# A two-layer graph convolution on one core: where the row sums stand, and which tiles share bytes

**Profiler page.** How to read it: one execution, slowest core, us unless ns; L and a number is a source line. 1 busy time by engine, 2 the same in 40 slices (tenths; PEclk the granted TensorE clock), 3 DMA queues, 4 the chain that set the end, 5 groups by cost and what they waited for, 6 DMA issues and landing times.

```text
span 762.0 us, 9953 instructions
## 1 busy us (share of the span) xinstructions
PE 717.1 (94%) x2864; PEld 545.8 (72%) x2864; DVE 536.0 (70%) x1280; ACT 331.2 (43%) x657; POOL 286.3 (38%) x325
## 2 busy tenths in 40 slices
PE   5399899998999989999899989999899998999995
PEld 4285788767886678867788578885788767886784
DVE  5938678675876858758777587766678686875625
ACT  3416166152751436533472525716166152652431
POOL 0111654215731256304643055421554225630444
PEclk9789999999999999999999999999999999999998
DMA  9833454143542514435413535223354243401001
GB/s 309 195 110 111 83 111 137 62 129 60 111 138 83 152 40 83 138 114 134 91 43 118 162 83 110 83 110 110 83 110 138 76 124 61 97 29 55 2 0 56
DMA packets 90868, 76.96 MB, mean 101 GB/s; under 512 B 71521, under 2 KB 72161, under 8 KB 90849
## 3 DMA queue, kind: packets, MB, share of 16 engines
q1 hardware_dynamic: 90848, 76.73, 37.2%
HBM read 51.52 MB, written 8.42 MB: 79 GB/s over the span
## 4 chain that ended last, share of the span: by engine, by line
PE 68%; DVE 15%; issue 6%; POOL 5%; ACT 3%; DMA 2%; DVEq 0%; SPq 0%; POOLq 0%; ACTq 0%
PE bank L698 16%; PE bank L776 16%; PE bank L691 14%; PE bank L747 11%; PE bank L787 10%; POOL feat L375 4%; DVE feat L410 2%; PE bank L767 2%; DVE junk L582 2%; DVE whole L607 2%; DVE junk L419 1%; DVE resid L643 1%; DVE sqsum L555 1%; DVE meansq L587 1%; DVE H L401 1%
## 5 line engine op out<-in xcount | busy, mean ns | idle before, releaser
L776 PE MATMUL bank<-feat,H 128*128 128x512 f32 x512 | 130.9, 414 | 14.8 <-POOL feat L375 14.8
L698 PE MATMUL bank<-HT,mid 128*128 128x512 f32 x512 | 120.5, 396 | 12.3 <-DVE whole L463 12.3
L776 PEld LDWEIGHTS bank<-feat,H 128*128 128x128 f32 x512 | 101.2, 199 | 41.5 <-POOL feat L375 20.0
L698 PEld LDWEIGHTS bank<-HT,mid 128*128 128x128 f32 x512 | 97.9, 191 | 33.4 <-issue 13.0
L787 PE MATMUL bank<-mid,HT 128*128 128x512 f32 x512 | 117.3, 389 | 0.0
L767 PE MATMUL bank<-w,hidT 128*128 128x257 f32 x512 | 113.9, 379 | 0.0
L747 PE MATMUL bank<-vT,w 128*128 128x512 f32 x256 | 111.3, 592 | 0.0
L787 PEld LDWEIGHTS bank<-mid,HT 128*128 128x128 f32 x512 | 96.1, 188 | 19.9
L463 DVE SCALAR_TENSOR_TENSOR whole<-bank,binv,scaled_lo 128x256 f32<-128x256 f32 x128 | 61.4, 480 | 68.1 <-ACT scaled_lo L310 44.9
L767 PEld LDWEIGHTS bank<-w,hidT 128*128 128x128 f32 x512 | 97.0, 189 | 14.9
L691 PE MATMUL bank<-feat,H 128*128 128x512 f32 x448 | 103.6, 391 | 1.3 <-DVE feat L410 1.2
(11 more groups left out here) (61 smaller groups left out, 772.5 us busy)
## 6 DMA issues: line engine op xcount, KB each, us to landing
adj_sb<-in_adj SPq DMA_DIRECT2D x64, 512.0 KB, 5.5
x_sb<-in_x SPq DMA_DIRECT2D x32, 256.0 KB, 4.0
out<-resid SPq DMA_DIRECT2D x32, 256.0 KB, 2.7
row<-in_adj SPq DMA_DIRECT2D x8, 512.0 KB, 3.6
row<-degrees SPq DMA_DIRECT2D x8, 512.0 KB, 4.5
HT<-H SPq DMA_TRANSPOSE x64, 4.2
w<-in_w2t SPq DMA_DIRECT2D x1, 512.0 KB, 3.8
w<-in_w1t SPq DMA_DIRECT2D x1, 512.0 KB, 4.7
```

Of the source, the lines that this page charges most:

```text
L698: mm = nc.tensor.matmul(banks[g][:, :], mid[:, k, part * D + b * P:part * D + (b + 1) * P], HT[:, k, h * BANK:(h + 1) * BANK], start=(k == ...
L776: mm = nc.tensor.matmul(banks[P_BANK[j]][:, :], H[:, k, j * P:(j + 1) * P], feat[:, k, :], start=(k == 0), stop=(k == K - 1))
```

**Starting point.**

- time, median of 3 runs (lowest to highest): 763.3 us (762.7 to 763.98)
- the profiled execution's own time: 763.75 us
- its span: 762.0 us
- mean granted TensorE clock, share of full speed: 0.976
- busy: TensorE / weight load: 717.1 / 545.8 us
- busy: VectorE / ScalarE / GpSimd: 536.0 / 331.2 / 286.3 us
- chain that ended last: TensorE / VectorE / issue / GpSimd: 68% / 15% / 6% / 5%
- p matmuls (L776), busy, idle before them: 130.9 us, 14.8 us
- s matmuls (L787), busy, idle before them: 117.3 us, 0.0 us
- v matmuls (L698), busy, idle before them: 120.5 us, 12.3 us
- u matmuls of graphs 1 to 7 (L691), busy, idle before them: 103.6 us, 1.3 us
- row sums (L419), 64 of them, busy: 82.0 us
- `dinv` spread from DRAM, issue to landing, median: 4.5 us

**Computes.**

```python
def hypergraph_conv(x, adj, W, b):
    N, C, _ = adj.shape
    H = (adj != 0).astype(x.dtype)
    w = adj.reshape(N, -1)[:, :C]                  # first row of adj
    xw = jnp.einsum('ncd,hd->nch', x, W)
    Dn = jnp.einsum('nce,ne->nc', H, w)            # the row sums
    Dn = jnp.where(Dn > 0, 1.0 / Dn, 0.0)          # dinv
    Be = H.sum(axis=1)
    Be = jnp.where(Be > 0, 1.0 / Be, 0.0)          # binv
    m = Be[:, :, None] * jnp.einsum('nce,nch->neh', H, xw)
    out = Dn[:, :, None] * jnp.einsum('nce,neh->nch', H, m)
    return out + b

h = jax.nn.relu(hypergraph_conv(x, adj, W1, b1))   # 256 -> 512
h = layer_norm(h, gamma, beta)
y = hypergraph_conv(h, adj, W2, b2)                # 512 -> 256
out = _layernorm(x + (y + x), axis=-1)
```

**Modification.** The row sums of the next graph leave the q stage: four go between the squares' sums in z, two ahead of p's combines and two among them; in the first graph they go between u's combines. `set_h16` moves ahead: four of its eight to the stores of v, two to the squares, two into q. vT, the squares and their sums now share the bytes of `feat`, hidT those of `mid`, and HT16 stands alone, so the transposes of the next graph are issued earlier, between the loads of `adj`. The weights row, the spread `dinv`, the diagonal and the beta columns have buffers of their own. `dinv` is written to DRAM in the order of the columns, and the store of v reads it without a stride. The first four blocks of p and s take steps of 4, 2 and 2. The casts of the next graph's H and x, which stood among the s blocks, lead s. The core of the diff:

```diff
         resid = sb("resid", [P, K, D])
+        feat_bytes = nc.sbuf_base
         feat = sb("feat", [P, K, 2 * D], F32R)
+        vT = nc.alloc_sbuf_tensor_at("vT", [P, DB, C], F32, offset=feat_bytes)
+        square = nc.alloc_sbuf_tensor_at("square", [P, 2, BANK], F32, offset=feat_bytes + 8192)
+        sqsum = nc.alloc_sbuf_tensor_at("sqsum", [P, CH, BANK], F32, offset=feat_bytes + 12288)
+        mid_bytes = nc.sbuf_base
         mid = sb("mid", [P, K, 2 * D], F32R)
+        hidT = nc.alloc_sbuf_tensor_at("hidT", [P, HB, C], F32, offset=mid_bytes)
         H16 = sb("H16", [P, K, C], BF16)
-        shared = nc.sbuf_base
         HT16 = sb("HT16", [P, K, C], BF16)
-        vT = nc.alloc_sbuf_tensor_at("vT", [P, DB, C], F32, offset=shared)
-        square = nc.alloc_sbuf_tensor_at("square", [P, 2, BANK], F32, offset=shared + 8192)
-        sqsum = nc.alloc_sbuf_tensor_at("sqsum", [P, CH, BANK], F32, offset=shared + 12288)
-        hidT = sb("hidT", [P, HB, C])
         w1 = sb("w1", [P, DB, DH])
...
-        row = sb("row", [P, C])
+        w_row = sb("w_row", [P, C])
+        dinv_row = sb("dinv_row", [P, C])
         junk = sb("junk", [P, C])
+        diagonal = sb("diagonal", [P, KH, P])
+        beta_cols = sb("beta_cols", [P, HB, P])
         b2_row = sb("b2_row", [P, D])
...
-        beta_cols = hidT[:, 0, 0:HB * P].rearrange("p (b m) -> p b m", b=HB)
-        dinv_cols = row[:].rearrange("q (p k) -> q k p", k=K)
         adj_in = [sem(f"adj_in{i}") for i in range(SLOTS)]
...
         EARLY = K - 2
-        P_ORDER = ([(j, range(EARLY)) for j in range(4)] + [(j, range(EARLY, K)) for j in range(4)]
-                   + [(j, range(K)) for j in range(4, K)])
+        P_ORDER = ([(j, range(4)) for j in range(4)] + [(j, range(4, EARLY)) for j in range(4)]
+                   + [(j, range(EARLY, K)) for j in range(4)] + [(j, range(K)) for j in range(4, K)])
...
             def load_weights_row(n):
-                sp.dma_start(row[:], adj[n, 0, :].partition_broadcast(P)).then_inc(w_in, 16)
+                sp.dma_start(w_row[:], adj[n, 0, :].partition_broadcast(P)).then_inc(w_in, 16)
...
                 sp.wait_ge(dinv_set, n + 1)
-                sp.dma_start(degrees.rearrange("(p k) -> p k", k=K), dinv[:]).then_inc(degrees_out, 16)
+                sp.dma_start(degrees.rearrange("(k p) -> p k", p=P), dinv[:],
+                             allow_slow_non_contiguous=True).then_inc(degrees_out, 16)
                 sp.wait_ge(degrees_out, 16 * (n + 1))
-                sp.dma_start(row[:], degrees.partition_broadcast(P)).then_inc(dinv_in, 16)
+                sp.dma_start(dinv_row[:], degrees.partition_broadcast(P)).then_inc(dinv_in, 16)
...
             def graph(n, first, last):
-                spread_dinv(n)
-                if not last:
+                if not last:
+                    if first:
+                        sp.wait_ge(h16_set, K)
                     for k in range(SLOTS):
                         load_adj(n + 1, k)
+                spread_dinv(n)
+                if not last:
+                    load_weights_row(n + 1)
                 if not first:
...
                 if not last:
-                    sp.wait_ge(v_set, (n + 1) * G)
-                    load_weights_row(n + 1)
-                    for k in range(SLOTS, K - 1):
+                    for k in range(SLOTS, K):
                         sp.wait_ge(h16_set, (n + 1) * K + k - SLOTS + 1)
                         load_adj(n + 1, k)
-                    sp.wait_ge(sum_lo, (n + 1) * CH)
-                    load_adj(n + 1, K - 1)
-                    for k in range(SLOTS):
-                        transpose_h(k)
+                        transpose_h(k - SLOTS)
                     for i in range(PAIRS):
...
                 if not last:
-                    odd_h(n + 1, 1)
-                    odd_h(n + 1, 3)
-                    odd_h(n + 1, 5)
+                    for i in range(PAIRS):
+                        x_high(n + 1, i)
+                        odd_h(n + 1, 2 * i + 1)
                 for j in range(K):
...
                                          scale=dinv[:, j:j + 1]).then_inc(s_scaled, 1)
-                    if not last:
-                        if j == 0:
-                            odd_h(n + 1, 7)
-                        elif j <= PAIRS:
-                            x_high(n + 1, j - 1)
...
                     dve.wait_ge(dsum_set, n * K + k)
-                nc.vector.tensor_tensor_reduce(out=junk[:], in0=H16[:, k, :], in1=row[:],
+                nc.vector.tensor_tensor_reduce(out=junk[:], in0=H16[:, k, :], in1=w_row[:],
                                                scale=1.0, scalar=0.0, op0=ALU.mult, op1=ALU.add,
...
                     x_low(0, k // 2)
-            for k in range(K):
-                row_sum(0, k)
-            degree_inverse(0)
             def output_stats(n, j):
...
                         set_b(j + 2)
+                    if first:
+                        row_sum(0, j)
...
                     dve.wait_ge(v_done, n * G + g + 1)
-                    nc.vector.tensor_tensor(
-                        vT[:, b, h * BANK:(h + 1) * BANK].rearrange("q (k p) -> q k p", p=P),
-                        banks[g][:, :].rearrange("q (k p) -> q k p", p=P),
-                        dinv_cols[:, h * KH:(h + 1) * KH, :], ALU.mult).then_inc(v_set, 1)
+                    nc.vector.tensor_tensor(vT[:, b, h * BANK:(h + 1) * BANK], banks[g][:, :],
+                                            dinv_row[:, h * BANK:(h + 1) * BANK], ALU.mult).then_inc(v_set, 1)
                 if first:
+                    degree_inverse(0)
                     dve.wait_ge(weights_in, 80)
...
                         output_pair(n - 1, i, n)
+                if not last:
+                    set_h16(n + 1, 0)
+                    set_h16(n + 1, 1)
+                if not first:
                     store_v(2)
+                if not last:
+                    set_h16(n + 1, 2)
+                    set_h16(n + 1, 3)
+                if not first:
                     store_v(3)
...
+                if not last:
+                    row_sum(n + 1, 0)
                 add_square(0, 1)
                 if not last:
-                    set_h16(n + 1, 0)
+                    row_sum(n + 1, 1)
                 add_square(0, 2)
                 if not last:
-                    set_h16(n + 1, 1)
+                    row_sum(n + 1, 2)
                 add_square(0, 3)
-                if not last:
-                    set_h16(n + 1, 2)
                 if not first:
...
                 residual(0)
+                if not last:
+                    set_h16(n + 1, 4)
                 add_square(1, 1)
                 if not last:
-                    set_h16(n + 1, 3)
+                    row_sum(n + 1, 3)
                 add_square(1, 2)
+                if not last:
+                    set_h16(n + 1, 5)
                 residual(1)
...
                         i = j % KH
-                        nc.vector.scalar_tensor_tensor(junk[:, i * P:(i + 1) * P],
+                        nc.vector.scalar_tensor_tensor(diagonal[:, i, :],
                                                        banks[SUM_BANK[h]][:, i * P:(i + 1) * P], 1.0 / DH,
...
                 node_sums(0)
...
                         node_sums(1)
-                    if not last:
-                        if i == 0:
-                            dve.wait_ge(sumsq_set, n * K + KH)
-                        elif i == 1:
-                            dve.wait_ge(sumsq_set, n * K + K)
-                        row_sum(n + 1, i)
+                    if not last and i < 2:
+                        set_h16(n + 1, 6 + i)
                     store_q(2 * i)
...
                 dve.wait_ge(q_lo, n * K + K)
+                if not last:
+                    row_sum(n + 1, 4)
+                    row_sum(n + 1, 5)
                 for j in range(K):
...
                     combine(j, p_scaled, p_whole, banks[P_BANK[j]])
-                    if not last:
-                        if j < K - SLOTS:
-                            set_h16(n + 1, SLOTS + j)
-                        else:
-                            row_sum(n + 1, j)
+                    if not last and 4 <= j < 6:
+                        row_sum(n + 1, j + 2)
                 if not last:
                     dve.wait_ge(p_done, n * K + K)
-                    even_h(n + 1, 0)
-                    even_h(n + 1, 2)
-                    even_h(n + 1, 4)
+                    for i in range(PAIRS):
+                        even_h(n + 1, 2 * i)
+                        x_low(n + 1, i)
                 for j in range(K):
...
                                                    add_lo[:, j % 2, :], ALU.mult, ALU.add).then_inc(s_set, 1)
-                    if not last:
-                        if j == 0:
-                            even_h(n + 1, 6)
-                        elif 2 <= j < 2 + PAIRS:
```

(11 more changed lines are left out.)

**Effect.** Faster: a run takes 2.5% less time than it did.

The changed kernel took 743.78 us (median of 4 runs, 743.45 to 745.68), the kernel before 763.42 us beside it (762.7 to 763.98). The ratio is 0.9748, with a 95% interval from 0.973 to 0.9767: 19.6 us less. The profiled execution took 745.68 us, with a span of 743.9 us and a mean granted clock of 0.98.

What follows compares the result with a forecast made beforehand. TensorE bounds the kernel, waiting only where other engines feed it late. 763.3 - 18 + 7 + 3 gave 755 us; as some of the 7 us may not come, the forecast was 753 us, from 745 to 760 us.

Steps and rivals of the forecast that it cites:

- 18 us gained in p: p matmuls in seven graphs: without row sums in q, the wait for GpSimd's low halves and stretched matmuls go, 16 to 20 us.
- 7 us lost ahead of q: Split of the first half's squares, held about 1 us by a row sum, starts q late in seven graphs: 5 to 8 us.
- 3 us lost in the first graph: Eight row sums between the combines put the degree inverse near 50 us; z starts about 3 us later than 57.82 us.
- The casts ahead of s: Casts moved ahead of s should cost nothing, since u waited only 1.2 us in all.
- the 2.5 us: Low halves for p: rounds about 1 us shorter for each middle pair land the last pair some 2.5 us earlier.
- The rival of a slower kernel: GpSimd's low halves stay at 2.46 us for another reason than row sums: about 773 us; chance of slower 0.07.

**Why the prediction was right or wrong.**

The forecast was 753 us, within 745 to 760 us, by a sum (755 us) of 18 us gained in p, 7 us lost ahead of q and 3 us lost in the first graph. The kernel got faster, but to 743.8 us, outside the range. The direction held, and so did the mechanism of the gain. The steps that failed: the 18 us left out the clock that falls behind TensorE's waits, about 8 us of the 26.7 us gained in p; the 7 us, for a GpSimd that is held beside a row sum, did not come; and 3.4 us were won in s and u, where nothing was forecast. The 3 us in the first graph were 12.1 us, which took back part of this. In the profiled executions 26.7 + 3.4 - 12.1 is 18.0 us.

**Main cause: p no longer waits for GpSimd's low halves.** Before, TensorE waited 14.8 us for them, since a row sum on VectorE ran while GpSimd made a pair of low halves, and the pair took 2.46 us; without one it takes 1.42 us, and the wait is gone. With four row sums put back into q the pair took 2.47 us again, p waited about 1.4 us in each of seven graphs and took 17.2 us more in all, and the kernel took 761.4 us. That this is nearly the old time is chance: against the kernel before, p still took 9.5 us less and s and u 3.4 us less, and the first graph lost 11.7 us up to p. The new order of blocks works on the same wait from the other side, as it puts 16 matmuls instead of four ahead of the third pair: in the kernel before, that line alone gave 745.8 us, 2 us from the whole change, with GpSimd as slow as ever. With the old order put back into the changed kernel, p waited again and the kernel took 751.4 us. The two gains don't add, since each takes most of the same wait. Alone, either leaves p at 15.8 to 16.0 us in a graph; together they bring it to 14.7 us, with no wait at all.

The Trainium skill, "SBUF — State Buffer", section "Who interferes with whom", says that a VectorE instruction with two inputs in SBUF contends with a GpSimd instruction that reads SBUF, and that the order of issue decides which one blocks. The trace agrees on both: a row sum reads H and the weights row; where it began ahead of the second low half, GpSimd stood still for about 1 us, and where GpSimd's split began 0.05 us earlier, the row sum took 2.31 us instead of 1.22 us.

**The gain in p, forecast as 16 to 20 us, was 26.7 us.** Added up over seven graphs, p took 129.7 us before and 103.0 us after. The forecast counted the waits (14.8 us) and a little stretching around them (1 to 5 us remain for that). It left out the clock: behind those waits p ran at a mean granted clock of 0.91 in five of seven graphs, and took 18.9 to 19.2 us there against 17.4 us in the two at 1.00, after waits nearly as long. That is 1.5 to 1.8 us each time, close to 8 us. Without them the gain is 18.7 us, inside the forecast. After, the clock is 1.00 in every p, and so it is with the order alone changed, whose waits last at most 0.55 us. The busy time of p, 130.9 us against 117.3 us for s with as many matmuls of the same shape, had pointed to it on the page; the forecast read it only as stretched matmuls.

**The casts ahead of s were forecast to cost nothing and won a little.** s and u together took 29.50 us in a graph before and 29.01 us after: 0.49 us in each of seven graphs, 3.4 us. With the 26.7 us this makes the 30.1 us by which the seven periods got shorter. u no longer waits for the last cast, 0.2 us in each of six graphs before; that the rest comes from the casts too is argued and not shown, as no run changed the casts alone. Nor did one undo the new sharing of bytes by itself.

**The 7 us that a row sum beside the split of the squares was to cost did not come.** The forecast took it that GpSimd is the one that is held where the two overlap, for about 1 us, so that q starts late. This step failed: the split began 0.05 us ahead of the row sum and kept its time (1.271 us on average, 1.273 us before), VectorE's row sum took 2.31 us instead of 1.22 us in each of the seven graphs, and q's matmuls began on time. The trace before had shown who is held there: a comparison begun 0.04 us behind the split took 1.78 us instead of 0.69 us, and the split 1.27 us.

The row sums in z were not free all the same. VectorE now does a row sum and a comparison among the second half's squares, instead of one comparison, and the first pair of low halves begins 5.77 us ahead of p instead of 6.82 us. So the last pair lands 1.5 us earlier, seen from p, and not the 2.5 us that the forecast took from the shorter rounds alone. With the new order of blocks this cost nothing: p has no wait. Only in one run, with `dinv` written as before, did the split of the first graph take 2.94 us with a row sum beside it; there VectorE had begun first, with a sum of squares, and TensorE waited 1.6 us.

**The 3 us in the first graph were 12.1 us.** The forecast saw that the inverse degrees come late, near 50 us, but put no price on the write of `dinv` in single values. That write takes 10.86 us from issue to the next step in the first graph, where 3.6 us had been enough before, and 8.3 us instead of 1.4 us in a later one; there it is hidden behind u and v. In the first graph the row sums between u's combines put it at 51.1 us, z waited 6.1 us for it, and then ran 17.0 us at a granted clock of 0.82 instead of 14.0 us. With the write in runs of eight values put back alone, the step took 1.41 us, the wait was gone, z took 14.0 us, and the kernel 737.6 us. The first graph still lost 3.6 us then, near the 3 us of the forecast, but that is chance: z began 1.9 us later because v did, not for `dinv`, and the rest is mainly the 1.6 us that TensorE waited for the split behind z.

The Trainium skill, "DMA: Bandwidth & Descriptors", section "Why small descriptors are slow (HBM only)", says that each packet carries a fixed overhead and each DMA operation a fixed amount of descriptor metadata. This case agrees in direction: the queue moved 98,016 packets instead of 90,848, which is 8 graphs times 896, the difference between 1,024 single values and 128 runs; with the runs back it was 90,848 again. Which of the page's two mechanisms takes the time, no run here shows.

The rival of a slower kernel, that the low halves would stay at 2.46 us for another reason than the row sums, is refuted by the 1.42 us after, and by the 2.47 us with four row sums back in q.

**What to carry to other kernels.**

When TensorE waits for a stream of small pieces, there are two ways out, making the pieces come sooner and taking more work that needs only the early ones; test each alone, because their gains overlap: here one line alone came within 2 us of the whole change. Count what a wait costs behind itself too: compare the busy time and the granted clock of that stage with a stage of the same matmuls that didn't wait. And price each change of layout in a small transfer by its number of pieces: 4 KB took several times longer once it went out value by value.

**What the runs showed of the hardware that was not expected.**

Two waits of 0.84 and 1.23 us were followed by a granted clock of 1.00 in two graphs and by 0.91, in a stage longer by about 1.6 us, in others; where the waits were at most 0.72 us each, every p stage of every run stayed at 1.00. Which graphs are hit could not be told from the waits.

A row sum and a GpSimd instruction that overlap don't share the loss: one keeps its time and the other takes longer by nearly the overlap (1.28 and 2.31 us in z of the changed kernel; 2.46 and 1.21 us in q before). In both, the one that began first, by 0.02 to 0.05 us, kept its time. A comparison of `set_h16`, which reads one tile, was held by the split in the same way: 1.78 instead of 0.69 us.

A write of 4 KB from 128 partitions took 1.4 us in runs of 32 bytes (3.6 us in the first graph before) and 8.3 to 10.9 us in single values.
